# Second pass of a five-pass graph kernel: separate operand signals, later squares, and four slots of 1 MB for adj

### What is the reference?

```python
h = relu(layernorm(x)); x = x + adj @ (h * (u >= 0.1) / 0.9)
h = relu(layernorm(x)); x = x + relu(concat([h, adj @ h / maximum(adj.sum(1), 1)], 1) @ W.T)
h = relu(layernorm(x)); x = x + (1 - 0.1 * h - 0.01 * (h * (adj @ h)).sum(1, keepdims=True))
h = relu(layernorm(x))
for W, b in ((W0, b0), (W1, b1), (W2, b2)):
    h = ((adj * adj) @ h) @ W.T + b
x = x + h
```

### What does the change do?

The ring for adj has four slots in place of five. The operands of each product have a semaphore of their own, so a phase waits only for those that it multiplies; in pass 2 a row is final for its chain after its last plain phase, and its square's accumulator is taken (take4), multiplied by the weights (turn4) and stored (keep4) in steps of their own, up to five phases after its last square. PSUM banks of pass 2 are released one by one. The chooser of visits may take a row's paired block before its diagonal one, and prefers the diagonal last among equals. The rest of the diff renames or declares what this uses.

```diff
@@ -12,7 +12,7 @@
 SPLIT = TB - 1
 SLOTS = 3
 
-NA = 5
+NA = 4
 NH = 2
 NX = 3
 ACC_BANKS = 6
@@ -36,7 +36,7 @@
 LONE_SQUARE = {2: 0}
 LONE_PLAIN = {3: 2}
 
-PE_STEPS = ("turn_h", "turn")
+PE_STEPS = ("turn_h", "turn", "turn4", "keep4", "keep2", "take4")
 CHAIN = {
     1: (("add",), ("stats",), ("root", "grow"), ("split",)),
     2: (("add",), ("stats",), ("root", "grow"), ("split",), ("stats2",), ("root2", "grow2"), ("split2",)),
@@ -44,8 +44,11 @@
     4: (("split",),),
     5: (("add",),),
 }
+MADE_BY = {0: 0, 1: 1, 2: 2, 3: 2, 4: 3, 5: 4}
+MAKES = {(1, "split"): 1, (2, "split"): 2, (2, "split2"): 3, (3, "split"): 4, (4, "split"): 5}
 PACES = ((2, 2, 4, 2.0), (2, 2, 4, 1.0), (1, 1, 3, 1.0), (1, 1, 2, 1.0), (1, 1, 2, 0.5), (1, 1, 2, 0.34), (0, 0, 1, 0.5),
          (0, 0, 1, 0.25), (0, 0, 0, 0.0))
+LATER4 = (2, 3, 5)
 PAIRED_FIRST = 1
 LAST_SPLIT_ROW = 11
 SPLIT_TILES = {1: SPLIT, 2: SPLIT, 3: SPLIT, 4: SPLIT, 5: 2}
...
@@ -124,12 +127,12 @@
     while any(left.values()):
         first = min(i for i in left if left[i])
         closed = [i for i in range(NB) if not held[i]]
-        candidates = [(i, c) for i in range(NB) if held[i] for c in left[i] if c in next_ready]
-        candidates += [(i, i) for i in closed[:2]]
+        candidates = [(i, c) for i in range(NB) if held[i] for c in left[i] if c == i or c in next_ready]
+        candidates += [(i, c) for i in closed[:2] for c in left[i] if c == i or c in next_ready]
         best = None
         for i, c in candidates:
             at = max(t, own_ready[c], next_ready[c] if c != i else 0.0)
-            opens = BANKS_OF_ROW[s][0] if c == i else whole - held[i] if i else 0
+            opens = BANKS_OF_ROW[s][0] * (not held[i]) if c == i else whole - held[i] if i else 0
             if c == i == 0:
                 opens = whole
             kept = 0 if i == first else whole - held[first]
@@ -139,11 +142,12 @@
                     at, have = when, have + n
             if opens and have < opens + kept:
                 continue
-            key = (at, i, c != i, c)
+            key = (at, i, c == i, c)
             if best is None or key < best:
                 best = key
                 taken = opens
-        at, i, paired, c = best
+        at, i, diagonal, c = best
+        paired = not diagonal
         free += sum(n for when, n in releases if when <= at) - taken
         releases = [(when, n) for when, n in releases if when > at]
         held[i] += taken
@@ -190,8 +194,9 @@
 
     def needs(self, v, squared):
 
-        made = {1: [], 2: [(1, v.j)], 3: [(2, v.j)], 4: [(3, v.j)], 5: [(4, v.j)]}[v.s]
-        return made + ([(v.s, v.j)] if v.paired and (squared or v.s < 3) else [])
+        if squared:
+            return {2: [3], 3: [3, 4] if v.paired else [3], 4: [4, 5] if v.paired else [4], 5: [5]}[v.s]
+        return {1: [0, 1] if v.paired else [0], 2: [1, 2] if v.paired else [1], 3: [2]}[v.s]
 
     def _add(self, v, squared):
         ph = Phase(len(self.phases), v, squared)
@@ -202,7 +207,7 @@
         self.phases = []
         held = None
         for v in self.visits:
-            if held and (v.s > 3 or held.ends_row and (held.s, held.r) in self.needs(v, not v.plain)):
+            if held and v.s > 3:
                 self._add(held, True)
                 held = None
             if v.plain:
@@ -223,8 +228,11 @@
                 ph.split_no = len(self.splits)
                 self.splits.append(ph)
         for ph in self.phases:
-            if ph.visit.ends_row:
-                self.row(ph.visit.s, ph.visit.r).final = ph.n
+            v = ph.visit
+            if v.ends_row and (v.s != 2 or not ph.squared):
+                self.row(v.s, v.r).final = ph.n
+            if ph.squared or v.ends_row:
+                self.row(v.s, v.r).final_square = ph.n
 
     def _splits(self):
 
@@ -250,24 +258,33 @@
         end = len(self.phases) - 1
         first = {}
         for ph in self.phases:
-            for key in self.needs(ph.visit, ph.squared):
-                first.setdefault(key, ph.n)
-        turns = sorted(self.rows.values(), key=lambda w: w.final)
-        self.turns = turns
-        limit = end
+            for m in self.needs(ph.visit, ph.squared):
+                first.setdefault((m, ph.visit.j), ph.n)
+        self.turns = sorted(self.rows.values(), key=lambda w: w.final)
+        limit = limit4 = end
         placed = []
-        for w in reversed(turns):
-            limit = min(limit, first.get((w.s, w.r), end + 1) - 1)
+        for w in reversed(self.turns):
+            chain = CHAIN[w.s]
+            until = []
+            for names in reversed(chain):
+                for name in names:
+                    limit = min(limit, first.get((MAKES.get((w.s, name)), w.r), end + 1) - 1)
+                until.insert(0, limit)
             assert limit >= w.final, (w.s, w.r, w.final, limit)
-            chain = CHAIN[w.s]
             for take, turn, begin, pace in PACES:
-                if w.final + max(take, begin + int(pace * (len(chain) - 1))) <= limit:
+                if w.final + max(take, turn) <= limit and all(w.final + begin + int(pace * k) <= until[k]
+                                                              for k in range(len(chain))):
                     break
-            at = [("turn_h", w.final)] if w.s == 2 else []
-            at += [("copy_h", w.final + take)] if w.s == 2 else []
+            at = [("turn_h", w.final), ("copy_h", w.final + take)] if w.s == 2 else []
             at += [("take", w.final + take), ("turn", w.final + turn)]
+            if w.s == 2:
+                at.append(("keep2", min(w.final + max(take, turn) + 2, limit)))
             for k, names in enumerate(chain):
                 at += [(name, w.final + begin + int(pace * k)) for name in names]
+            if w.s == 2:
+                for k, name in enumerate(("take4", "turn4", "keep4")):
+                    at.append((name, min(w.final_square + LATER4[k], limit4)))
+                limit4 = min(limit4, w.final_square + LATER4[0])
             placed.append((w, at))
             limit = min(limit, w.final + take)
         for w, at in reversed(placed):
@@ -280,6 +297,14 @@
     def _banks(self):
         free = [(b, None) for b in range(ACC_BANKS)]
         held = {}
+
+        def released(steps):
+            for done, step in steps:
+                for name in ("lone", "pair"):
+                    last = {(2, "lone"): "take4", (2, "pair"): "keep2"}.get((done.s, name), "take")
+                    if step == last and (done, name) in held:
+                        yield held.pop((done, name)), (done, name)
+
         for ph in self.phases:
             v = ph.visit
             w = self.row(v.s, v.r)
@@ -294,15 +319,13 @@
             for b in wanted:
                 if b not in w.bank:
                     if not free:
-                        free += [(bank, done) for q in self.phases[ph.n:ph.n + 2] for done, step in q.steps
-                                 if step == "take" and done.final < ph.n for bank in held.pop((done.s, done.r), ())]
+                        free += [x for q in self.phases[ph.n:ph.n + 2] for x in released(
+                            (done, step) for done, step in q.steps if done.final < ph.n)]
                     bank, previous = free.pop(0)
                     w.bank[b] = bank
-                    held.setdefault((w.s, w.r), []).append(bank)
+                    held[w, b] = bank
                     ph.opens.append((b, previous))
-            for done, step in ph.steps:
-                if step == "take":
-                    free += [(b, done) for b in held.pop((done.s, done.r), ())]
+            free += released(ph.steps)
 
     def _turned(self):
 
...
@@ -514,19 +537,17 @@
 
         @block.tensor
         def _(pe):
-            waited = {"h": 0, "preset": False}
-
-            def open_bank(ph, name, previous):
-                if previous is not None:
-                    pe.wait_ge(*released_act(previous))
-                    if previous.s != 5:
-                        pe.wait_ge(*released_dve(previous))
-
-            def released_act(w):
-                return {1: kept[1], 2: kept[2], 3: kept[3], 4: kept[4], 5: lhs_act[5]}[w.s], w.i + 1
-
-            def released_dve(w):
-                return {1: tall_dve[1], 2: tall_dve[2], 3: lhs_dve[3], 4: lhs_dve[4]}[w.s], w.i + 1
+            waited = [0] * 6
+
+            def open_bank(previous):
+                if previous is None:
+                    return
+                w, name = previous
+                if name == "lone":
+                    pe.wait_ge({1: tall_act[1], 2: lhs_act[2], 3: tall_act[3], 5: lhs_act[5]}[w.s], w.i + 1)
+                else:
+                    pe.wait_ge(kept[w.s], w.i + 1)
+                    pe.wait_ge({1: tall_dve[1], 2: tall_dve[2], 3: lhs_dve[3], 4: lhs_dve[4]}[w.s], w.i + 1)
 
             def wait_turned_bank(w, name):
 
@@ -622,6 +643,14 @@
```

(68 more changed lines are left out.)

### What does the profiler show before the change?

The page is one execution under the profiler, slowest core; times in us unless marked ns, Lnnn a source line. Parts: engine busy times, 40 slices in busy tenths (PEclk is TensorE's granted clock), DMA queues, the critical chain, the costliest instruction groups (busy, mean ns, idle before and its releaser), DMA issues. The chain is left out here.

```text
span 3249.9 us, 32243 instructions
## 1 busy us (share of the span) xinstructions
PE 3170.9 (98%) x11330; PEld 2044.1 (63%) x11330; DVE 2471.5 (76%) x3154; ACT 2050.3 (63%) x1480; POOL 135.9 (4%) x183
## 2 busy tenths in 40 slices
PE   8999999999988999999989999999999999999999
PEld 4666665544455667666656766666666677755555
DVE  8777788887767888888867778788887777755554
ACT  2344333200256778877768776776667888888886
POOL 1000000000000000000001110000000000000000
PEclk9999999999989999999999999999999999999999
DMA  9899899888734555555545555555568899999996
GB/s 358 350 351 339 335 330 327 306 299 298 272 121 152 188 205 197 210 205 203 204 145 191 189 193 199 189 197 198 198 225 305 340 334 342 353 378 378 381 372 255
DMA packets 124079, 862.27 MB, mean 265 GB/s; under 512 B 15437, under 2 KB 15886, under 8 KB 21518
## 3 DMA queue, kind: packets, MB, share of 16 engines
q1 hardware_dynamic: 115200, 838.91, 69.6%
q0 software_dynamic: 6912, 18.88, 1.7%
q10 hardware_dynamic: 1806, 2.43, 0.2%
HBM read 851.77 MB, written 8.39 MB: 265 GB/s over the span
## 5 line engine op out<-in xcount | busy, mean ns | idle before, releaser
L863 DVE TENSOR_TENSOR lo<-adj,hi 128x1536 fp32r<-128x1536 f32 (+2 forms) x986 | 1591.0, 1619 | 576.3 <-ACT hi L744 553.0
L547 PE MATMUL ps<-hi,h 128*128 128x512 f32 (+1 forms) x4340 | 1552.6, 483 | 7.9 <-ACT hi L744 7.5
L744 ACT ACTIVATE hi<-adj 128x1536 fp32r<-128x1536 f32 (+2 forms) x727 | 992.3, 1368 | 754.5 <-PE ps L547 636.5
L547 PEld LDWEIGHTS ps<-hi,h 128*128 128x128 f32 (+1 forms) x4340 | 822.5, 191 | 602.1 <-issue 450.5
L547 PE MATMUL ps<-adj,h_whole 128*128 128x512 f32 (+1 forms) x2112 | 1091.1, 599 | 20.8 <-ACT adj L737 12.9
L737 ACT ACTIVATE adj<-adj 128x2048 f32<-128x2048 f32 x528 | 994.6, 1901 | 17.8 <-DMA adj<-adj_in 12.9
L547 PE MATMUL ps<-lo,h 128*128 128x512 f32 (+1 forms) x2690 | 792.1, 397 | 20.3 <-DVE lo L863 19.4
L547 PEld LDWEIGHTS ps<-lo,h 128*128 128x128 f32 (+1 forms) x2690 | 504.2, 189 | 159.0 <-DVE lo L863 42.4
L547 PEld LDWEIGHTS ps<-adj,h_whole 128*128 128x128 f32 (+1 forms) x2112 | 392.0, 191 | 237.1 <-issue 171.3
L547 PE MATMUL ps<-adj,h_raw 128*128 128x512 f32 x684 | 317.3, 595 | 14.7 <-DVE h L827 14.7
L856 DVE TENSOR_SCALAR hi<-adj 128x1536 fp32r<-128x1536 f32 (+1 forms) x259 | 235.5, 909 | 94.1 <-ACT adj L737 79.2
(11 more groups left out here) (89 smaller groups left out, 911.8 us busy)
## 6 DMA issues: line engine op xcount, KB each, us to landing
adj<-adj_in SPq DMA_DIRECT2D x800, 1024.0 KB, 4.9
x_s<-xb POOLq DMA_DIRECT2D x48, 128.0 KB, 2.6
xb<-x_s POOLq DMA_DIRECT2D x48, 128.0 KB, 3.1
xb<-x_in POOLq DMA_DIRECT2D x32, 128.0 KB, 5.2
u<-u_in ACTq DMA_DIRECT2D x8, 256.0 KB, 7.1
out<-xb POOLq DMA_DIRECT2D x16, 128.0 KB, 3.1
wide<-wide_in ACTq DMA_DIRECT2D x1, 128.0 KB
w<-w_in ACTq DMA_DIRECT2D x1, 64.0 KB
```

The lines of the kernel that those rows point to most:

```text
L547: return nc.tensor.matmul(out, st, moving, start=start, stop=False, skip_group_check=True)
L744: nc.scalar.activation(hi[:, z % NH, 0:ph.tiles, :], adj[:, slot, 0:ph.tiles, :], ACT.Copy).then_inc(hi_act, 1)
L863: nc.vector.tensor_tensor(lo[:, z % NH, 0:ph.tiles, :], adj[:, slot, 0:ph.tiles, :], hi[:, z % NH, 0:ph.tiles, :].bitcast(F32), ALU.subtra ...
```

### How fast was the old version?

| | before |
|---|---|
| time, median of 3 | 3251.77 us |
| profiled execution, time | 3251.65 us |
| profiled execution, span | 3249.9 us |
| TensorE busy | 3170.9 us (98%) |
| VectorE busy | 2471.5 us (76%) |
| ScalarE busy | 2050.3 us (63%) |
| DMA, mean over the span | 265 GB/s, 862 MB |
| mean granted TensorE clock | 0.992 |
| TensorE busy in 1600 to 1700 us | 90.8 of 100 us, granted clock 0.93 |
| hi by ScalarE / lo by VectorE, last pass (128x1024), mean of one | 1.06 us / 1.23 us |

### Did it help?

The kernel now needs 1.5% less time.

The changed kernel takes 3202.11 us (median of four runs, 3199.68 to 3206.97), against 3251.94 us for the kernel before in the same comparison. The ratio is 0.9851 with a 95% interval of 0.9836 to 0.9866: 1.5% faster, 50 us, where 20 us were forecast, and outside the stated range.

A forecast was written before the change was run, and what follows sets the result against it. It took TensorE to bound the kernel, transfers close behind, with time lost around the second pass. Gains of 25 and 5 us less 10 us for four slots: 3251.8 - 30 + 10 = 3232 us, range 3206 to 3260.

The forecast's parts named there:

- What bounds the kernel: TensorE, transfers close behind; time lost around the second pass: 40.0 us idle in 300 us, about 13 us of lower clock.
- The price per row: Second pass, early rows: 5.9 us plus a last square leave the wait, some 8 us for each of four to six rows.
- The discount: Second pass: 32 to 48 us counted as only 25 us, since squares need the second operand and idle time partly moves.
- Clock and start of the third pass, 5 us: Gain beside the second pass's 25 us: 5 us for the clock and the start of the third pass.
- What four slots cost, 10 us: Transfer-heavy stretches: four slots fit, but bursts at row ends do not; 1.25% of about 800 us, 10 us lost.
- the 800 us that would pay: About 800 transfer-heavy us on which the prediction charged the four slots 1.25%, 10 us.
- The way to the other side: First and last pass: transfers, one block fewer outstanding, set the pace, costing 32 us, giving 3264 us; slower had chance 0.21.

### Why the direction was right and the size wrong

The main cause of the measured gain is that the early rows of the second pass no longer wait for each other as long. In the kernel before, a plain phase (a product with adj) had to wait for both operands of the row that had just ended, though it uses only the first, and a row's chain of steps began only after the row's last square phase (a product with the squares of adj). The changed kernel takes the seventh row's accumulator 46.6 us earlier than the kernel before, 7.8 us per row over six rows, and the lead at the end of the pass is 52.6 us. With both parts of the rule put back (a plain phase waits for both operands, and the chain starts after the last square) the kernel took 3233.4 us in place of 3202.1 and the second pass 36.8 us longer, 70% of those 52.6 us. Each part alone carries about half of that loss: with the later chain start alone put back it took 3216.9 us, with the wait for both operands alone 3219.8 us.

- **What bounds the kernel: right.** The prediction put the lost time around the second pass, 40.0 us of idle TensorE and some 13 us of lower clock in 300 us. In the same stretch 9.8 us of idle time are left. It said that the next block waits for the vector engine's chain. Directly that was so for only 5.2 of the 41.2 us that TensorE idled in the second pass; 34.4 us were waits for a block's square, hi or lo, which VectorE and ScalarE make in between the chain's steps (17.7 us of them for lo). TensorE is granted less clock where it idles: 0.95 on average there before the change and 0.99 after, and 0.95 again with both parts of the rule put back. "TensorE: Matmul & The Clock Gate" of the Trainium skill, section "What's actually happening", says that the engine's clock is throttled by default and that activity releases it; these three stretches agree.
- **The price per row: right in sum, by luck.** The prediction reckoned 5.9 us for the second operand and 2.6 us for a last square (half of a 5.2 us pair), some 8 us for each of four to six rows, 32 to 48 us; measured were 46.6 us over six. But with both parts put back six rows took only 37.3 us longer, 6.2 us per row: the other 9.3 us come from the rest of the change. At the first of these rows the plain phase starts 5.4 us earlier (884.73 against 890.17), and from there to the next accumulator it takes 3.2 us less. A last square costs more than 2.6 us. Because a square is put off until after the next visit's plain phase, the chain before the change waited for both, from about 895.5 to 900.7, 5.2 us. And the chain does not start at once: in the changed kernel the row's last plain phase ends at 889.6, but the vector engine takes the accumulator at 892.11, directly behind the second operand of the row before (891.84 + 0.36).
- **The discount: this is the step that failed.** The prediction cut its own 32 to 48 us to 25 because squares still need the second operand and idle time "only moves". It did not move: in the second pass TensorE's idle time fell by 31.6 us, from 41.2 to 9.6, and its busy time by 21.0 us, most of it, by estimate, through the higher clock; the lead grows from row to row and is kept to the end of the third pass (58.8 us). The 25 us for the second pass should have been 52.6. The prediction had the size in hand: the idle time and lower clock that it read around this pass, 40.0 and 13 us, make 53 us.
- **Clock and start of the third pass, 5 us: too small.** The clock's share is inside the 52.6 us: about 14 us by estimate, from 0.98 against 1.00 over 723.6 busy us. So of the 27.6 us by which the second pass beat its 25 us, only 6.6 are idle time (31.6 against 25), and the clock, of which the prediction had 13 us in its own rows, is the larger part. The start and length of the third pass bring another 6.2 us. It takes its first row 3.3 us sooner after the second pass's last one, and is itself 2.9 us shorter; it has fewer clearing matmuls, of 0.39 us each, 33 fewer in the whole kernel, a term that the prediction did not have. The earlier start of the third pass is not the work of the two parts: with both put back it stays (28.4 us after the last row of the second pass, 28.5 in the changed kernel, 31.7 before).
- **What four slots cost, 10 us: right in kind, a little small.** With five slots the changed kernel took 3188.5 us, so one slot costs 13.6 us; with four slots the kernel before took 3259.1 us, 8.7 us more than with five. The cost lies in passes 4 and 5 (7.4 and 5.8 us in the changed kernel; how they divide is loose, since pass 4 took from 434.6 to 439.9 us in the traces of the six versions of the changed kernel with four slots, against 432.4 with five), where ScalarE's waits for a block fall from 69.0 to 18.5 us with the fifth slot. The first pass, which the prediction counted among the 800 us that would pay, pays nothing: its last accumulator is copied at 858.6 us with four slots and was at 858.5 with five. "DMA: Bandwidth & Descriptors" of the Trainium skill, section "Anatomy of one DMA — SWDGE (gpsimd) path", gives, for transfers that GpSimd issues, about 2.0 us fixed and the bytes at 436 GB/s; for 1 MB that would be an estimate of 4.4 us. The blocks here are issued by SyncE, which that section does not cover, and the shortest landing in the last pass before the change was 4.7 us.
- **The way to the other side** had the transfers set the pace at a cost of 32 us. The loss came by that way, 13.6 us, but in passes 4 and 5 and not in the first.

With the two parts, the order of blocks and the slots set aside, part of the gain stays open. When the old order of blocks was put back beside both parts, the second pass took 754.0 us, 5.0 us more; the old order alone moved the kernel by only 2.1 us (3204.2 us). That leaves 10.8 us of the second pass for the square's own steps, the banks released one by one and the square that may stay behind at a row's end, which were not tried one by one.

### What carries over to other kernels?

When rows depend on each other, write down when each starts its chain, before and after: the difference per row times the rows whose wait is exposed is the gain, and a discount needs a row of the profile that shows what would take the time up again. A counter that stands for several products makes each consumer wait for the last of them; one signal per product, and side work (here the squares) behind the chain, are worth most where there is least other work to fill in. Taking a slot out of a ring costs time only where the slots times the time per block come near a transfer's time plus the time that the block is in use. So look at each pass by itself: here two of five passes paid. And an engine's wait is named after the last thing that was missing: if that is a block's lo or square, look at what stood ahead of it on the engine that makes it.

### What did the runs show of the hardware?

With four slots the times scatter more. The changed kernel ran between 3199.7 and 3207.0 us with four slots and between 3188.2 and 3189.9 with five; the kernel before between 3254.1 and 3266.0 with four (ten runs) and between 3247.1 and 3252.5 with five (13 runs). And a transfer share below 1 does not mean that a slot is spare: in the fourth pass, with a DMA share of 0.90, ScalarE's squares idled 20.4 us in 340 us with four slots and 0.1 us with five:

```profile
L760 ACT ACTIVATE adj<-adj 128x2048 f32<-128x2048 f32 x109 | 205.4, 1906 | 20.4 <-DMA adj<-adj_in 19.8
```

is the line of the changed kernel (count | busy us, mean ns of one | idle before it), and

```profile
L760 ACT ACTIVATE adj<-adj 128x2048 f32<-128x2048 f32 x112 | 207.7, 1899 | 0.1
```

that of the same kernel with five slots, both from 2450 to 2790 us.
